# One-hots of eight segments per instruction in the count stage of a graph network, and segment tables over 125 partitions

### Which function is being tuned?

```python
# layer 1 (first step): agg[src] += msg[dst]
msg = (Xn @ msg_w + msg_b)[dst]
agg = jax.ops.segment_sum(msg, src, num_segments=n)
...
# layer 3, three times: the mean over incoming edges
msg = x[src]
agg = jax.ops.segment_sum(msg, dst, num_segments=n)
deg = jax.ops.segment_sum(jnp.ones((src.shape[0],), x.dtype), dst, num_segments=n)
h_neigh = agg / jnp.maximum(deg, 1.0)[:, None]
return x @ w_self + h_neigh @ w_neigh + b
```

### Which lines change?

- A VectorE instruction now compares `iota` with 16 broadcast keys (source and destination of eight segments) and writes 128 x 2048 one-hots; the copies of the keys are gone, since source and destination keys are interleaved in one table `seg_key`.
- TensorE's loop covers 32 segments instead of 16. It loads four words of bounds once, and the 16 columns of each half ahead of that half.
- The starts of the 625 cells and their changes of value go through DRAM to be laid out as 125 partitions x 5; a chunk then takes five steps over 125 partitions and one over 25 in place of 25 steps.
- The id scatters are split as 0 to 475, 475 to 535 and from 535 between the three stages, instead of 0 to 360, 360 to 440 and from 440.

```diff
+GC = 8
-SEG_LOOPS = SEG // STEP
+SEG_LOOPS = SEG // (Q * GC)
+HALF = Q * GC // 2
...
 def segment_stage
+                sp.dma_start(flat_dram[0:1, :].rearrange("a (d s) -> (a d) s", d=NB), start[R]).then_inc(reloaded, 16)
+                sp.dma_start(flat_dram[1:2, :].rearrange("a (d s) -> (a d) s", d=NB), change[R]).then_inc(reloaded, 16)
+                sp.wait_ge(reloaded, 32)
+                sp.dma_start(spread_out[:], flat_dram.rearrange("t (p j) -> p t j", j=F)).then_inc(reloaded, 16)
...
-                    for s in range(NB):
-                        pe.matmul(pc[:, x % 2, 0, 0:w], k.ones_h[R, :], past[:, n % 4, 0:w], start=(s == 0), stop=(s == NB - 1))
...
+                    for j in range(F + 1):
+                        if j < F:
+                            pe.matmul(pc[:, x % 2, 0, 0:w], k.ones_h[RF, :], past[:, n % 4, 0:w], start=(j == 0), stop=(j == F - 1))
+                            mm = pe.matmul(pc[:, x % 2, 1, 0:w], change_h[:, j:j + 1].to_broadcast([NBK // F, P]), past[:, n % 4, 0:w],
+                                           start=(j == 0), stop=(j == F - 1))
+                        else:
+                            mm = pe.matmul(pc[:, x % 2, 2, 0:w], k.ones_h[R, :], past[R, n % 4, 0:w], start=True, stop=True)
...
 def counts_stage
-                            reuse(dve, accumulated, n, Q, each=G)
-                            dve.wait_ge(staged, n + 1)
-                            for g in range(G):
-                                dve.tensor_scalar(src_hot[:, s, g, :], k.iota_h[:], src_key[:, s, g:g + 1], None, ALU.is_equal)
-                                ins = dve.tensor_scalar(dst_hot[:, s, g, :], k.iota_h[:], dst_key[:, s, g:g + 1], None, ALU.is_equal)
-                            ins.then_inc(onehots, 1)
-                            if not isinstance(n, int) or n + Q < Q * SEG_LOOPS:
-                                keys_of(n + Q, s)
+                            reuse(dve, accumulated, n, Q, each=GC)
+                            dve.tensor_tensor(hot[:, s].rearrange("p g t e -> p (g t) e"), over_blocks(k.iota_h[:], [P, 2 * GC, P]),
+                                              wide(k.seg_key[:, ds(n * GC, GC), :].rearrange("p g t -> p (g t)"), 2 * GC, [P, 2 * GC, P]),
+                                              ALU.is_equal).then_inc(onehots, 1)
...
                 with pe.Fori(0, SEG_LOOPS) as i:
-                    pe.load(registers, k.seg_at[0:1, ds(i * Q * G, Q * G)])
                     pe.load(until, k.seg_free[0:1, ds(i * Q, Q)])
                     for reg, least in zip(until, bounded):
                         pe.reg_alu(least, reg, 2, ALU.max)
...
+                    for h in range(2):
+                        half = registers[h * HALF:(h + 1) * HALF]
+                        pe.load(half, k.seg_at[0:1, ds(i * (2 * HALF) + h * HALF, HALF)])
...
+                        for s in (2 * h, 2 * h + 1):
+                            pe.wait_ge(onehots, i * Q + s + 1)
+                            pe.wait_ge(freed, free[s])
+                            for g in range(GC):
...
-        attention_stage(k, by_dst, sum0, even0, IdScatter(k, by_src, "ia", 0, 360))
+        attention_stage(k, by_dst, sum0, even0, IdScatter(k, by_src, "ia", 0, 475))
...
-        segment_stage(k, by_dst, IdScatter(k, by_src, "ic", 360, 440))
-        counts_stage(k, count_dst, count_src, IdScatter(k, by_src, "id", 440, FULL + 1))
+        segment_stage(k, by_dst, IdScatter(k, by_src, "ic", 475, 535), flat_dram)
+        counts_stage(k, count_dst, count_src, IdScatter(k, by_src, "id", 535, FULL + 1))
```

More of the change, by code:

```diff
@@ L651, in tmp_tiles, with segment_stage @@
     return mask[:].rearrange("p s i -> p (s i)")[:, 0:J]
-def segment_stage(k, o, ids):
+def segment_stage(k, o, ids, flat_dram):
     nc = k.nc
@@ L663, in segment_stage @@
     R = slice(0, NB)
+    F = 5
+    RF = slice(0, NBK // F)
+    reloaded, shaped = k.sem("sg_reloaded"), k.sem("sg_shaped")
     with ExitStack() as c:
@@ L667, in segment_stage @@
         grid = k.sb("sg_grid", [P, 10, NB], F32, c)
-        change = k.sb("sg_change", [P, NB], BF16, c)
-        past = k.sb("sg_past", [NB, 4, 512], BF16, c)
+        change = k.sb("sg_change", [P, NB], F32, c)
+        spread_out = k.sb("sg_spread_out", [NBK // F, 2, F], F32, c)
+        change_h = k.sb("sg_change_h", [NBK // F, F], BF16, c)
+        past = k.sb("sg_past", [NBK // F, 4, 512], BF16, c)
         tile = k.sb("sg_tile", [P, SEG], F32, c)
@@ L684, in _ @@
             def _(sp):
-                sp.wait_ge(laid, 3)
+                sp.wait_ge(laid, 4)
+                sp.dma_start(flat_dram[0:1, :].rearrange("a (d s) -> (a d) s", d=NB), start[R]).then_inc(reloaded, 16)
+                sp.dma_start(flat_dram[1:2, :].rearrange("a (d s) -> (a d) s", d=NB), change[R]).then_inc(reloaded, 16)
+                sp.wait_ge(reloaded, 32)
+                sp.dma_start(spread_out[:], flat_dram.rearrange("t (p j) -> p t j", j=F)).then_inc(reloaded, 16)
                 sp.dma_start(k.seg_ends[0:1, :].rearrange("a (d s) -> a d s", d=NB), whole[R, 3, :]).then_inc(flat, 16)
@@ L703, in _ @@
                         pe.wait_ge(taken, x - 1)
-                    for s in range(NB):
-                        n = x * NB + s
+                    for j in range(F + 1):
+                        n = x * (F + 1) + j
                         pe.wait_ge(pasts, n + 1)
-                        pe.matmul(pc[:, x % 2, 0, 0:w], k.ones_h[R, :], past[:, n % 4, 0:w], start=(s == 0), stop=(s == NB - 1))
[L708 to L711, removed]
+                        if j < F:
[4 more added lines that the diff above has]
+                            mm = pe.matmul(pc[:, x % 2, 2, 0:w], k.ones_h[R, :], past[R, n % 4, 0:w], start=True, stop=True)
                         mm.then_inc(summed, 1)
@@ L740, in _ @@
                     act.wait_ge(expanded, x + 1)
-                    act.copy(k.seg_lo[:, at:at + w], px[:, 1, 0:w]).then_inc(out_a, 1)
+                    act.copy(k.seg_key[:, at:at + w, 1], px[:, 1, 0:w]).then_inc(out_a, 1)
             @block.vector
@@ L768, in _ @@
                 dve.wait_ge(based, 2)
-                link(dve.tensor_tensor(change[R, 0:1], val[R, 0:1], px[R, 0, 1:2], ALU.subtract))
+                dve.tensor_tensor(change[R, 0:1], val[R, 0:1], px[R, 0, 1:2], ALU.subtract).then_inc(laid, 1)
+                dve.wait_ge(laid, 4)
                 dve.tensor_scalar(key[:, 0, :], o.slot[:, :, 0], 0.0, -4096.0, ALU.is_lt, ALU.mult).then_inc(keyed, 1)
@@ L777, in _ @@
                 dve.wait_ge(keyed, 3)
+                dve.wait_ge(reloaded, 48)
+                dve.tensor_copy(change_h[:], spread_out[:, 1, :]).then_inc(shaped, 1)
+                dve.wait_ge(shaped, 1)
                 for x, (at, w) in enumerate(chunks):
-                    for s in range(NB):
-                        n = x * NB + s
+                    for j in range(F + 1):
+                        n = x * (F + 1) + j
                         if n >= 4:
                             dve.wait_ge(summed, n - 3)
-                        dve.tensor_scalar(past[:, n % 4, 0:w], iota_seg[R, at:at + w], start[R, s:s + 1], None, ALU.is_ge
+                        rows, first = (RF, spread_out[:, 0, j:j + 1]) if j < F else (R, start[R, 0:1])
+                        dve.tensor_scalar(past[rows, n % 4, 0:w], iota_seg[rows, at:at + w], first, None, ALU.is_ge
                                           ).then_inc(pasts, 1)
-                    dve.wait_ge(summed, (x + 1) * NB)
+                    dve.wait_ge(summed, (x + 1) * (F + 1))
                     link(dve.tensor_scalar(part[:, 0:w], pc[:, x % 2, 2, 0:w], float(P * NB), float(-P * (NB - 1)), ALU.mult, ALU.add))
@@ L791, in _ @@
                     dve.wait_ge(taken, x + 1)
-                    groups = slice(at // G, (at + w) // G)
+                    groups = slice(at // GC, (at + w) // GC)
                     link(dve.tensor_copy(slot_i[:, 0, 0:w], slot_f[:, 0:w]))
@@ L796, in _ @@
                     dve.tensor_scalar(k.seg_at[0:1, at:at + w], slot_i[:, 1, 0:w], 2 * P, None, ALU.mult)
-                    dve.tensor_scalar(k.seg_free[0:1, groups], slot_i[:, 0, 0:w].rearrange("a (n g) -> a n g", g=G)[:, :, G - 1], 2, 2,
+                    dve.tensor_scalar(k.seg_free[0:1, groups], slot_i[:, 0, 0:w].rearrange("a (n g) -> a n g", g=GC)[:, :, GC - 1], 2, 2,
                                       ALU.mult, ALU.add)
@@ L811, in _ @@
                         hots_of(x + 2)
-                    dve.tensor_tensor(k.seg_src[:, at:at + w], px[:, 0, 0:w], negsb[:, at:at + w], ALU.add).then_inc(out_v, 1)
+                    dve.tensor_tensor(k.seg_key[:, at:at + w, 0], px[:, 0, 0:w], negsb[:, at:at + w], ALU.add).then_inc(out_v, 1)
 def counts_stage(k, by_block, by_far, ids):
     nc = k.nc
-    onehots, staged, accumulated, freed, kept, cleared = (k.sem("ct_" + s) for s in (
-        "onehots", "staged", "accumulated", "freed", "kept", "cleared"))
```

(52 more changed lines are left out.)

### What did one profiled run look like?

The page is one execution under the profiler, slowest core; times in us unless marked ns, Lnnn a source line. Parts: engine busy times, 40 slices in busy tenths (PEclk is TensorE's granted clock), DMA queues, the critical chain, the costliest instruction groups (busy, mean ns, idle before and its releaser), DMA issues. The chain is left out here.

```text
span 5978.7 us, 108483 instructions
## 1 busy us (share of the span) xinstructions
PE 4054.4 (68%) x27840; PEld 3339.3 (56%) x27841; DVE 3606.1 (60%) x11532; ACT 1572.5 (26%) x4579; POOL 3146.9 (53%) x3236
## 2 busy tenths in 40 slices
PE   4333333299987556538577777764899999949775
PEld 3222222299963444434466666664788888835333
DVE  7444444388886888866677777775544444450123
ACT  2000000299950356620111111111233333310000
POOL 1777777677426773000277777750677777710000
PEclk9955555599976555559788888876999999979888
DMA  7121111322200245517122222240223233336643
GB/s 226 53 54 54 52 54 52 67 54 52 52 26 15 78 120 146 159 41 264 54 77 76 77 77 77 77 61 11 73 77 77 76 77 77 76 43 246 241 177 141
DMA packets 597905, 536.15 MB, mean 90 GB/s; under 512 B 315474, under 2 KB 531278, under 8 KB 584990
## 3 DMA queue, kind: packets, MB, share of 16 engines
q1 hardware_dynamic: 481182, 370.32, 20.6%
q0 software_dynamic: 116608, 164.52, 10.8%
HBM read 389.07 MB, written 145.43 MB: 89 GB/s over the span
## 5 line engine op out<-in xcount | busy, mean ns | idle before, releaser
L1283 POOL DMA_INDIRECT es_rows<-table_kv,es_far x832 | 813.6, 978 | 876.2 <-ACT es_far L1277 648.0
L1283 POOL DMA_INDIRECT ms_rows<-table_a,ms_far x832 | 812.6, 977 | 457.4 <-ACT ms_far L1277 235.4
L275 POOL DMA_INDIRECT rows_by_dst<-rk_rows,at x782 | 757.5, 969 | 351.1 <-issue 237.8
L275 POOL DMA_INDIRECT ids_by_src<-src_meta,at x782 | 760.6, 973 | 279.2 <-issue 246.3
L440 PE MATMUL rk_po<-rk_rhs,rk_oht 128*128 128x200 f32 x400 | 203.1, 615 | 619.2 <-DVE rk_m L592 619.2
L881 PE MATMUL ct_slots<-ct_src_hot,ct_dst_hot 128*128 128x128 bf16 x1408 | 366.6, 285 | 283.3 <-issue 160.6
L440 PEld LDWEIGHTS rk_po<-rk_rhs,rk_oht 128*128 128x128 f32 x400 | 102.5, 317 | 642.0 <-DVE rk_m L592 524.0
L1040 PE MATMUL es_sums<-es_rows,es_woh 128*128 128x193 f32 x1664 | 425.3, 412 | 0.0
L1601 DVE TENSOR_SCALAR ms_oht<-ms_nodes,iota_col 128x512 bf16<-128x512 f32 x208 | 156.1, 751 | 380.1 <-PE ms_nodes L1047 378.3
L608 DVE TENSOR_TENSOR rk_weighed<-rk_rows,att_m 128x512 f32<-128x512 f32 x100 | 69.8, 698 | 520.1 <-DMA rk_rows<-in_edge_attr 520.1
L853 DVE TENSOR_SCALAR ct_src_hot<-iota_h,ct_src_key 128x128 bf16<-128x128 bf16 x1408 | 363.3, 263 | 32.2 <-PE ct_slots L883 22.1
(11 more groups left out here) (463 smaller groups left out, 10285.3 us busy)
## 6 DMA issues: line engine op xcount, KB each, us to landing
sg_gs_rows<-count_src SPq DMA_DIRECT2D x75, 1600.0 KB, 6.2
count_src<-ct_out SPq DMA_DIRECT2D x625, 64.0 KB
gs_rows<-count_dst SPq DMA_DIRECT2D x25, 1600.0 KB, 6.1
count_dst<-ct_out SPq DMA_DIRECT2D x312, 128.0 KB
rows_by_dst<-blank_row SPq DMA_DIRECT2D x1, 28288.0 KB
at_rows<-rows_by_dst SPq DMA_DIRECT2D x208, 136.0 KB
ms_feat<-rows_by_dst SPq DMA_DIRECT2D x208, 128.0 KB
rk_rows<-in_edge_attr SPq DMA_DIRECT2D x390, 64.0 KB
```

Of the source, the lines that this page charges most:

```text
L275: pool.indirect_dma_start(table, bass.IndirectOffsetOnAxis(ap=at[0:lanes, place:place + 1], axis=0), rows[0:lanes], None).then_inc(sent, 16)
L1283: pool.indirect_dma_start(rows[:, s, g, 0:table.shape[1]], None, table, bass.IndirectOffsetOnAxis(ap=far[:, s, g:g + 1], axis=0)).then_inc ...
```

### How fast was the old version?

| | |
|---|---|
| time, median of 3 runs | 5983.52 us (5974.48 to 5996.06) |
| the profiled execution's own time | 5980.49 us |
| its span, mean granted clock | 5978.7 us, 0.785 |
| attention stage, first to last matmul | about 1125 to 1732 us |
| steps over the starts of cells | 1752.1 to 1822 us, 75 of them |
| count stage, first to last matmul | 1882.0 to 2568.5 us |
| id scatters on GpSimd, first and last start | 1122.9 and 2312.3 us, 782 of them |
| TensorE's granted clock in the count stage | 0.50 |

### What was predicted before the run?

Count stage and segment tables lie on the path that sets the end, with TensorE bounding the count stage after the change: 5984 - 130 (count stage) - 48 (tables) = 5806 us, range 5740 to 5875.

### Did it help?

The kernel now needs 2.4% less time.

The changed kernel takes 5841.59 us (median of 4 runs, 5837.99 to 5846.63) against 5983.83 us of the kernel before on the same chip: 0.9762 of its time, 95% interval 0.9742 to 0.9781, 142 us less. Forecast were 5806 us with a range of 5740 to 5875 us, 178 us less.

What follows compares the result with a forecast made beforehand.

Steps and rivals of the forecast that it cites:

- VectorE had set the pace of the count stage: Count stage: TensorE waits some 0.7 us per 16-segment loop for VectorE's one-hots; with the wide comparison VectorE drops out as bound.
- a set 1.9 us: Count stage before: eight small comparisons of 263 ns and two key copies give four segments in about 1.9 us.
- bound of 2.8 us: Count stage: the eight-segment comparison of 2048 elements takes at most 2.8 us, estimated from a 512-element tensor-tensor at 698 ns.
- The strongest way to slower: Count stage: wide comparison at half rate, 5.6 us per eight segments; stage 985 us, time about 6230 us; slower overall 0.03.
- The way to faster: Count stage: denser matmuls raise the clock; VectorE or ScalarE then bounds the stage near 480 us, time 5740 us.
- TensorE as the next bound: Count stage: TensorE needs 12.5 us per 32 segments, 44 times that, 550 us; the stage gives back about 130 us.
- the gaps of register work: TensorE's count loop: two register gaps take 4.2 us together instead of 5.7, as four words, four bounds and one branch go.
- ScalarE's pace: Count stage, second half: ScalarE copies and clears 156 pairs at perhaps 1.45 us, 225 us, a little over TensorE's share; 10 us added.
- The trip through DRAM: Segment tables: the trip costs about 6 us, set against 54 us saved by 57 fewer steps.
- the 48 forecast: Segment tables: 18 of 75 steps of 0.95 us remain; less the trip through DRAM, gain 48 us.
- 60 scatters, 77 us, fit into a stage of 83 us: Segment tables: GpSimd's 60 scatters, 1.28 us apart, take 77 us and fit in a stage of about 83 us.
- the forecast of 316 us for 247 of them: Count stage: GpSimd's 247 scatters, 1.28 us apart, take 316 us and fit.

### Why the forecast came out right, and which of its terms missed

**The main cause: VectorE had set the pace of the count stage, and the wide comparison took it off the path.** The forecast said so and it holds. One comparison of 2048 elements takes 2.29 us for eight segments, where sixteen small ones and four key copies took about 4 us. This timeline of the kernel before shows one set of eight small ones and its two copies, 2202.95 to 2204.84 us:

```profile
2202.95 0.26 DVE L853 TENSOR_SCALAR ct_src_hot<-iota_h,ct_src_key 128x128 bf16<-128x128 bf16 x1
2203.12 0.27 DVE L854 TENSOR_SCALAR ct_dst_hot<-iota_h,ct_dst_key 128x128 bf16<-128x128 bf16 x1
...
2204.52 0.17 DVE L844 COPY ct_src_key<-seg_src 128x4 f32 x1 [0.15 <-DVE ct_dst_hot L854]
2204.62 0.17 DVE L845 COPY ct_dst_key<-seg_lo 128x4 f32 x1
2204.84 0.25 DVE L853 TENSOR_SCALAR ct_src_hot<-iota_h,ct_src_key 128x128 bf16<-128x128 bf16 x1
```

The small ones start 0.16 us apart and overlap. The forecast gave a set 1.9 us and cited their mean of 263 ns, which doesn't give it: eight times 263 ns are 2.1 us without the copies. With the small comparisons and key copies put back alone, everything else as changed, the kernel took 5943.86 us instead of 5841.59 us and the count stage 693.8 us instead of 595.3 us: some 100 of the 142 us. The forecast's bound of 2.8 us, four times a 512-element operation of 698 ns, was too high, which cost nothing, as VectorE has slack either way: if the two operations are of one kind, each carries a fixed part, by estimate 698 - 512 x (2291 - 698) / 1536, about 167 ns. The Trainium skill ("VectorE: DVE Perf Modes", "The TRN2 errata — SBUF-src ops pay a fixed extra latency per instruction") gives (N + 151) / 0.96 ns for a float32 tensor-tensor add, 2291 ns for N = 2048 and 691 ns for N = 512. The traces agree within 1.1%: 2291 ns for this comparison, which writes bf16, and 698 ns for the 512-element operation.

**The strongest way to slower, a comparison at half the rate, didn't occur**: 2.29 us, not 5.6 us.

**The way to faster, a rising clock, did occur in part and gave nothing.** The forecast put 5740 us on it; a count stage of 480 us instead of its 560 us gives 5726 us in its own sum. The granted clock was 0.50 throughout the count stage before and 0.52 to 0.63 after, since it now changes between its two levels. But two matmuls inside a group start as far apart at either level, in the changed kernel at full clock (0.23 us each) and then at half (0.28 us):

```profile
2005.26 0.23 PE L886 MATMUL ct_slots<-ct_hot 128*128 128x128 bf16 x1
2005.38 0.23 PE L887 MATMUL ct_slots<-ct_hot 128*128 128x128 bf16 x1
...
2012.17 0.28 PE L887 MATMUL ct_slots<-ct_hot 128*128 128x128 bf16 x1
2012.29 0.28 PE L886 MATMUL ct_slots<-ct_hot 128*128 128x128 bf16 x1
```

The mean distance is 0.126 us after the 249 short ones and 0.126 us after the others. So the clock doesn't set this distance, though the forecast's words "0.13 us apart at half clock" suggest it; what does stays open.

**TensorE as the next bound: right, its loop sized too short.** I forecast 12.5 us per 32 segments; it is 13.27 us in the mean, 581 us from the first matmul to the last where I had 560. Two terms are short: the matmuls with the steps between groups (8.53 against 8.3 us), where the difference is waits in the last quarter, and the gaps of register work, 4.74 against 4.2 us. I had counted 1.5 us saved per 32 segments by loading the bounds once; before they were 5.50 us, so 0.76 us were saved. With the bounds loaded ahead of each half again the gap there grew by 0.4 us and the stage by 10.9 us: register work is bare on TensorE's path, but four words and four maxima cost half of what I took them for. The longer loop was worth little by itself: with the small comparisons put back it shortened the count stage from 698.5 to 693.8 us only. The other half, the wide comparison with the old loop of 16 segments, wasn't run. By an estimate from the trace before, TensorE alone would then need 7.08 us inside groups, 5.50 us in gaps and six steps of 0.32 us, 14.5 us per 32 segments or 638 us, so that some 55 of the 100 us should need both parts. Why the usual gap is 0.2 to 0.3 us longer than the shortest one stays open; it is as long with the scatters over, and with ScalarE's clearing cut to 8 columns.

**The last quarter: ScalarE's pace was right, but another engine is slower still.** I gave ScalarE's copying and clearing 1.45 us a pair of cells, and added 10 us for it. The pace is near 1.48 us where cells are small: the last two eighths of the segments run at 13.5 and 14.6 us per 32 against 12.95 us in the four after the first, which is some 12 us in all (5.5 loops an eighth). But with ScalarE's clearing cut from 0.59 to 0.17 us a pair (8 of 512 columns, so that the counts are wrong) the kernel took 5839.61 us, no less. ScalarE by itself does need 1.45 us, 1.19 us a pair and a longer distance after every eighth pair, where it loads registers. But SyncE issues three stores a pair back to back, 0.43 us and twice some 0.48 us, 1.48 us with the time between them, and with the clearing cut ScalarE waits for its buffers to be stored instead. That the 1.45 us came so near the pace of the slower engine is luck.

**The tables: the steps as forecast, the end of the stage not.** The trip through DRAM took 4 us where I had 6, of which VectorE stood idle for 1.48 us, and the tables themselves were ready 46 us earlier in their stage, near the 48 forecast. The step that failed is that 60 scatters, 77 us, fit into a stage of 83 us. I left out the scatter that took 6.27 us and the wait until the last ones had landed, some 7 us. GpSimd held the stage for 9 us beyond the others; with 48 scatters there instead of 60 it was 85.7 us instead of 93.4 us, and the kernel took 5831.56 us in its one run.

**The scatters of the count stage: the forecast of 316 us for 247 of them failed, at no cost.** They took 484 us, as a scatter that meets a wide comparison takes 1.9 us in the median instead of 0.96 us; I had carried over the 1.28 us from one start to the next that stood beside the small comparisons. With those put back a scatter takes 0.961 us in the mean again. The new split of the scatters hid this: with the old one (360, 80 and 342) the changed kernel took 5912.73 us, the count stage ending 45.7 us after the last matmul (7.0 us in the changed kernel), when GpSimd's last scatters had landed. So the split, which I had only checked for fit, protects 71 us of the gain. The Trainium skill ("SBUF — State Buffer", "Who interferes with whom") says that a VectorE instruction with two SBUF inputs contends with a GpSimd instruction that reads SBUF; this trace agrees for scatters whose indices and rows lie in SBUF: 152 of the 212 that met a comparison took over 1.5 us, none of the other 35 did. No run here separates the two inputs of the comparison from its length.

### What carries over to other kernels?

Where an engine builds many small tiles, count its start-to-start distance with the copies around them, not the operation alone: one operation with broadcast operands for 16 tiles was worth some 100 us here. Once that engine is off the path, size the next one's own loop, its register loads, its loop end and the queue that issues the stores behind it, from distances between starts. A background stream that fit before may not fit beside the new instruction: see when its last transfer lands in every stage, and move work to the stages with slack before the barrier shows it.

### What did the runs show of the hardware that was not expected?

- An indirect scatter of GpSimd takes 0.96 us beside VectorE's 128-element bf16 comparisons with a per-partition scalar and 1.9 us in the median (0.96 to 7.35 us) when it meets a 2048-element tensor-tensor comparison; VectorE's own 2.29 us are the same with the scatters and after them (2.27 to 2.35 us over all 176).
- SyncE needs about 1.48 us to issue three stores of 128, 64 and 64 KB, and held that pace with ScalarE's own work cut from 1.19 to 0.77 us a pair (register loads after every eighth pair not counted).
- The granted clock of TensorE rose from 0.50 in the count stage before to 0.56 to 0.63 in most of it after, as a mix of its levels of 1.2 and 2.4 GHz, and the distance between two matmuls inside a group stayed at 0.126 us (0.885 us over 7, 1.893 us over 15), at either level. Before the rise VectorE's small comparisons had held TensorE up in nearly every loop; with them put back it was 0.50 again.
- TensorE's gap for loading 16 words into registers is some 1.6 us at its shortest, with four words and four maxima more 2.0 us, and with the loop's end 2.6 us.
